# Edge aggregations in pairs of steps, and the mix stage in another order

## The chip, the cores and the metric

The kernel runs as one program on one core of a Trainium2 chip. The metric is the device time of one execution in microseconds (us). The engines are TensorE (PE, with its weight loads as PEld), VectorE (DVE), ScalarE (ACT), GpSimd (POOL) and the sync engine (SP), which here only issues transfers. They run their own instruction lists and meet at semaphores.

## What is computed

Two layers of a graph network over 6250 nodes of 256 channels and 100000 edges: message passing, a token mixer and a mixture of experts in each. The change touches two pieces of the first layer. The weighted aggregation over edges is done twice:

```python
h = jax.nn.relu(x @ w1 + b1)
msg = ew[:, None] * h[src]
agg = jax.ops.segment_sum(msg, dst, num_segments=x.shape[0])
h = agg @ w2 + b2
return jax.nn.relu(_bn(h, g, b))
```

The mix takes what these give (z), the normalised input xn and a matrix kv that was made earlier. It is followed by the router of the first experts:

```python
# x + _L0_gnn_ref(xn, ...) + _L0_mix_ref(xn[None], ...)[0], then
mu = jnp.mean(x, axis=-1, keepdims=True)
var = jnp.mean(jnp.square(x - mu), axis=-1, keepdims=True)
xn = (x - mu) * jax.lax.rsqrt(var + EPS) * gamma + beta
logits = jnp.einsum('bsd,de->bse', xn, Wr) + br
top_vals, top_idx = jax.lax.top_k(logits, K)
```

Beside both runs a piece of the second layer that needs nothing from the first: `sum3d`, the sum of 128 edge attributes per source node (`segment_sum(edge_attr, src)`).

## The kernel before

The kernel is a row of stages with a barrier of all engines between them. Nodes stand in 49 tiles of 128 rows (the last has 106).

**Aggregation** (`aggregate`, called as "a1" and "a2"). The edges, sorted by target, are cut into 832 steps of 128. For a step POOL issues one indirect DMA (L622) that gathers 128 rows of h_d into `msg`; DVE makes a 128x128 matrix `pick` (L635) that holds the edge's weight where its target is; PE multiplies the two in four passes of 128x128 (L671; an fp32 matmul shows as two) into a PSUM bank `part`; DVE adds the bank to the columns of the target tile in `acc` (L649), whose place comes from a register. 13 steps are a window, four windows a turn of the loop. A window's gathers come in parts of 3, 4, 3 and 3 steps (`PARTS`), with one semaphore for each part. Three semaphores tie the engines, all of them step by step: `pick_ready`, `summed` (PE is done with a step) and `added` (DVE is). POOL waits before each part until the steps up to 14 before the part's end are summed (`LEAD`). Picks are made 8 steps ahead. After the seventh step of most windows (b == 6) DVE also makes one batch of one-hot matrices for a count (L723, 128x2048 bf16, and L725, 128x1024), which PE multiplies at the end of that window (L755).

**Mix stage** (`mix_and_gate_stage`, "mg"). It works on pairs of tiles. On DVE a pair goes through: `stats` (mean and variance of x), `apply` (xn), `mix` (four passes that make x1, then x1's mean and variance), `second_norm`, `third_norm` (y), `take_logits`. ACT takes the square roots (L936) and copies transposed tiles out of PSUM; PE transposes xn and z and multiplies xn with kv (`turn_xn`, `mix`), transposes y and multiplies it with the router's weights (`turn_y`, `score`). Each engine's list is written out by hand over p = 0 to 23, and `asked_at` holds the order in which the roots are asked for.

**The edge sums beside it** (`sums`, class EdgeSums). Each pair of the mix stage also serves one group of 8 chunks of 128 edges: DVE compares keys (`make_equal`, L342) and chooses target rows for the group before (`choose_rows`, L351 to L357), PE sums (L369), ACT evicts (L379), and POOL issues 8 indirect DMAs that add the sums in memory (`scatter`, L397). POOL starts a group when its rows are chosen; ACT may evict a group when POOL has passed the third chunk after the group four before it. In the mix stage POOL scatters 25 groups, the first of which is ready when the stage begins.

Of the kernel before, what the change touches and what calls it, by code (L numbers as in the profile page):

```python
# [9 lines left out]
ALU = mybir.AluOpType  # L10
# [24 lines left out]
def ds(start, n):  # L35
    return bass.ds(start, n)
# [520 lines left out]
def aggregate(k, tag, table, src_i, rel, weight, first_row, acc, counts, first_batch, clear=None):  # L557
# [3 lines left out]
    R = BANKS - 1  # L561
# [3 lines left out]
    AHEAD = 8  # L565
# [3 lines left out]
    with ExitStack() as c:  # L569
# [8 lines left out]
        pick = [sb(f"pick{b}", [P, P]) for b in range(K)]  # L578
        part = [c.enter_context(nc.psum_tensor(f"{tag}_part{b}", [P, 4, P], F32)) for b in range(BANKS)]
        idx_ready, pick_ready = sem("idx_ready"), sem("pick_ready")  # L580
# [3 lines left out]
        block = c.enter_context(nc.Block())  # L584

# [9 lines left out]
        def _(act):  # L595
            def indices(n, h):
                act.wait_ge(summed, n * K + K)
                nc.scalar.copy(idx[h][:], src_i[:, ds(n * K, K)]).then_inc(idx_ready, 1)  # L598
# [6 lines left out]
            def window(n, i, h):  # L605
                indices(n + 2, (h + 2) % W)
# [5 lines left out]
        def _(pool):  # L612
            pool.sem_inc(summed, 2 * D)

            def window(n, i, h):
                pool.wait_ge(idx_ready, n + 1)
                for first, last in zip(PARTS, PARTS[1:]):
                    pool.wait_ge(summed, n * K + (last + 2 * D - LEAD))
# [8 lines left out]
        def _(dve):  # L627
# [5 lines left out]
            def make_pick(s, slot):  # L633

                nc.vector.tensor_scalar(pick[slot][:], k.ramp[:], rel[:, ds(s, 1)], weight[:, ds(s, 1)],  # L635
                                        ALU.is_equal, ALU.mult).then_inc(pick_ready, 1)

            for b in range(AHEAD):
                make_pick(b, b)

            def window(n, i, h):
# [16 lines left out]
        def _(pe):  # L658
            pe.sem_inc(added, R)
            counts.tensor_start(pe)  # L660

            def window(n, i, h):
                for b in range(K):
# [4 lines left out]
                    pe.wait_ge(pick_ready, s + 1)  # L668
                    pe.wait_ge(added, s + 1)
                    for half in (0, 1):  # L670
                        mm = nc.tensor.matmul(part[b % BANKS][:, half, :],  # L671
                                              msg[(h % 2) * K + b][:, half * P:(half + 1) * P],
                                              pick[b][:], start=True, stop=True)
                    mm.then_inc(summed, 1)
# [874 lines left out]
def mix_and_gate_stage(k, ctx, tag, z, kv, x1_d, y_d, hots, weights, sums, first):  # L1549
# [6 lines left out]
    with ExitStack() as c:  # L1556
# [26 lines left out]
        for p in range(PAIRS + 1):  # L1583
            asks += [(p, 2)] + ([(p + 1, 0), (p + 1, 1)] if p < PAIRS else [])
# [2194 lines left out]
```

## Time and profile before

| | us |
|---|---|
| median of 3 runs | 6283.83 (6282.88 to 6290.9) |
| the profiled execution's own time | 6292.87 |
| its span | 6291.1 |
| DVE busy | 3065.1 (49%) |
| PE busy | 3769.4 (60%) |
| POOL busy | 4322.8 (69%) |
| aggregation a1, first to last gather | 495.65 to 1588.08 |
| aggregation a2, first to last gather | 1891.55 to 2963.07 |
| mix stage, DVE's first to last instruction | 3110.43 to 3550.12 |

Positions are counted from the span's start. Since the stages follow one another at barriers, the time is a sum over stages, and each has its own limit; a share of the whole span says little. The time that a stage gives back is the time by which its last engine ends earlier.

### The profile page before, as it was taken

The numbers are of one execution on the slowest core, as the hardware profiler recorded it, in microseconds if no ns is written. First come the engines' busy times: TensorE is split into PE (matmuls) and PEld (weight loads), VectorE is DVE, ScalarE is ACT, GpSimd is POOL, SyncE is SP. The second block draws the span as 40 slices with busy tenths as digits, with TensorE's granted clock in tenths as the row PEclk, the third lists the DMA queues.
The fourth block names the chain that finished last, engine by engine and source line by source line (L and its number), as shares of the span: only waits on it lengthen the run. The fifth ranks groups of instructions, "written<-read, shape, count | busy, mean of one in ns | idle before, by whom it ended". The sixth has DMA issues, their size and how long they took to land. (4 is left out here: it accounts for less than half of the span.)

```text
span 6291.1 us, 72663 instructions
## 1 busy us (share of the span) xinstructions
PE 3769.4 (60%) x19025; PEld 3205.6 (51%) x19025; DVE 3065.1 (49%) x8150; ACT 927.8 (15%) x2358; POOL 4322.8 (69%) x3891
## 2 busy tenths in 40 slices
PE   3776666666485656666455339978787974273400
PEld 2555556665355555555255238866556763262300
DVE  4445666666426566565477776535462211021027
ACT  1220000000310000000322113333432211011100
POOL 2886777777577777776577667875345777777762
PEclk7667887878777788778655569999868987686755
DMA  6775333333463333333477747868333222121126
GB/s 188 136 133 189 101 101 100 101 102 101 74 126 106 102 103 103 102 103 93 82 137 140 186 116 159 168 125 237 96 108 93 52 58 45 23 58 38 32 70 206
DMA packets 691170, 691.16 MB, mean 110 GB/s; under 512 B 97292, under 2 KB 608872, under 8 KB 690076
## 3 DMA queue, kind: packets, MB, share of 16 engines
q0 software_dynamic: 244480, 323.25, 25.4%
q1 hardware_dynamic: 424416, 320.93, 17.0%
q10 hardware_dynamic: 21948, 43.73, 1.8%
q14 instruction: 256, 2.10, 0.1%
q8 instruction: 70, 1.15, 0.1%
HBM read 483.85 MB, written 203.71 MB: 109 GB/s over the span
## 5 line engine op out<-in xcount | busy, mean ns | idle before, releaser
L622 POOL DMA_INDIRECT a_msg<-h_d,a_idx x1664 | 1652.5, 993 | 546.1 <-issue 457.2
L397 POOL DMA_INDIRECT sums_d<-ss_total,ss_row_i x784 | 1269.5, 1619 | 518.0 <-issue 354.4
L671 PE MATMUL a_part<-a_pick,a_msg 128*128 128x128 f32 x6656 | 1143.8, 339 | 790.8 <-DMA a_msg<-h_d,a_idx 439.3
L671 PEld LDWEIGHTS a_part<-a_pick,a_msg 128*128 128x128 f32 x6656 | 1048.3, 246 | 886.4 <-DVE a_pick L635 712.7
L3314 POOL DMA_INDIRECT es_edge<-gat_rows_d,el_idx x1024 | 988.2, 965 | 326.6 <-issue 291.2
L649 DVE TENSOR_TENSOR acc<-acc,a_part 128x256 f32 x1664 | 700.4, 421 | 837.4 <-PE a_part L671 691.9
L635 DVE TENSOR_SCALAR a_pick<-ramp,conv_rel,conv_weight 128x128 f32<-128x128 f32 x1680 | 623.2, 372 | 1.5
L2362 PE MATMUL e_yp<-e_w,e_hid 128*128 128x256 f32 (+1 forms) x1568 | 359.4, 386 | 413.6 <-ACTq L2326 413.6
L2362 PEld LDWEIGHTS e_yp<-e_w,e_hid 128*128 128x128 f32 (+1 forms) x1568 | 302.7, 194 | 458.2 <-ACTq L2326 415.2
L2350 PE MATMUL e_hp<-e_xT,e_w 128*128 128x256 f32 (+1 forms) x1600 | 352.5, 376 | 17.2 <-DMA e_w<-in_L_ffn_W 17.2
L2304 DVE TENSOR_TENSOR e_y<-e_yp,e_b 128x512 f32<-128x512 f32 (+1 forms) x100 | 68.1, 681 | 579.0 <-PE e_yp L2362 576.5
L598 ACT COPY a_idx<-conv_src 128x13 int32 (+1 forms) x132 | 26.6, 204 | 2092.2 <-PE a_part L671 2041.5
L2350 PEld LDWEIGHTS e_hp<-e_xT,e_w 128*128 128x128 f32 x1600 | 300.5, 191 | 57.6 <-issue 17.3
L3348 DVE TENSOR_TENSOR es_edge<-es_edge,es_a_dst 128x768 f32<-128x768 f32 (+1 forms) x6 | 5.2, 869 | 556.1 <-DMA es_edge<-gat_rows_d,el_idx 556.0
L342 DVE TENSOR_TENSOR ss_equal<-ss_key_row,ss_key 128x1024 f32<-128x1024 f32 x98 | 119.5, 1220 | 224.8 <-PE in_sums L369 119.9
L2324 ACT ACTIVATE e_hid<-e_hp,e_b1c 128x256 f32<-128x256 f32 (+1 forms) x400 | 154.9, 470 | 478.9 <-PE e_hp L2350 478.0
L2106 PE MATMUL e_yp<-e_wd,e_hid 128*128 128x256 f32 x896 | 207.6, 386 | 1.0 <-DVEq L2188 1.0
L2096 PE MATMUL e_hp<-e_xT,e_wu 128*128 128x256 f32 x896 | 205.1, 382 | 2.8 <-DVE e_wu L2160 2.1
L2106 PEld LDWEIGHTS e_yp<-e_wd,e_hid 128*128 128x128 f32 x896 | 169.7, 194 | 23.0 <-issue 1.3
L2096 PEld LDWEIGHTS e_hp<-e_xT,e_wu 128*128 128x128 f32 x896 | 167.4, 192 | 24.5 <-DVE e_wu L2160 2.4
L2978 POOL DMA_INDIRECT gm_zi<-biased_d,gm_in_i x49 | 50.0, 1021 | 136.9 <-DVE gm_t L3231 90.5
L1997 POOL DMA_INDIRECT y_rows_d<-dp_y,assigned x98 | 104.9, 1070 | 54.0 <-issue 28.9
(502 smaller groups left out, 5829.3 us busy)
## 6 DMA issues: line engine op xcount, KB each, us to landing
ss_key_row<-keys_d SPq DMA_DIRECT2D x98, 512.0 KB, 5.5
ss_pay<-in_edge_attr SPq DMA_DIRECT2D x97, 512.0 KB, 6.2
a_msg<-h_d,a_idx POOLq DMA_INDIRECT x1664, 2.8
experts_d<-e_y SPq DMA_DIRECT2D x96, 256.0 KB
cb_y<-experts_d SPq DMA_DIRECT2D x48, 512.0 KB, 5.1
es_edge<-gat_rows_d,el_idx POOLq DMA_INDIRECT x1024, 2.4
y_rows_d<-node_h ACTq DMA_DIRECT2D x28, 512.0 KB
e_xs<-y_rows_d SPq DMA_DIRECT2D x56, 256.0 KB, 3.5
```

The costliest lines, as they stand in the source:

```text
L342: self.nc.vector.tensor_tensor(self.equal[b % 2][:], self.key_row[b][:], self.key[:, ds(n * B, B)].unsqueeze(2).broadcast_to([P, B, P]), A ...
L397: nc.gpsimd.indirect_dma_start(self.out_d[q], bass.IndirectOffsetOnAxis(ap=self.row_i[n % 4][:, j:j + 1], axis=0), self.total[n % 4][:, j, ...
L622: nc.gpsimd.indirect_dma_start(msg[(h % 2) * K + b][:], None, table, bass.IndirectOffsetOnAxis(ap=idx[h][:, b:b + 1], axis=0)).then_inc(ga ...
L635: nc.vector.tensor_scalar(pick[slot][:], k.ramp[:], rel[:, ds(s, 1)], weight[:, ds(s, 1)], ALU.is_equal, ALU.mult).then_inc(pick_ready, 1)
L649: nc.vector.tensor_tensor(acc[:, :, ds(at[b], P)], acc[:, :, ds(at[b], P)], part[b % BANKS][:, 0:2, :], ALU.add).then_inc(added, 1)
L671: mm = nc.tensor.matmul(part[b % BANKS][:, half, :], msg[(h % 2) * K + b][:, half * P:(half + 1) * P], pick[b][:], start=True, stop=True)
L2096: mm = nc.tensor.matmul(hp[u][:, j, :], wu[u][:, (ci * H + j) * P:(ci * H + j + 1) * P], xT[u][:, ci, :], start=ci == 0, stop=ci == 1)
L2106: mm = nc.tensor.matmul(yp[:, a, :], hid[u][:, j, a * P:(a + 1) * P], wd[u][:, j * C:(j + 1) * C], start=j == 0, stop=j == H - 1)
L2324: nc.scalar.activation(hid[e % 2][:, j, 0:w], hp[e % 2][:, j, 0:w], ACT.Gelu, bias=b1[:, e * H + j:e * H + j + 1])
L2350: mm = nc.tensor.matmul(hp[e % 2][:, j, 0:w], w1[:, e, ci, j * P:(j + 1) * P], xT[u][:, ci, 0:w], start=ci == 0, stop=ci == 1)
L2362: mm = nc.tensor.matmul(yp[e % 2][0:r, a, :], hid[e % 2][:, j, a * P:a * P + r], w2[:, e, j, :], start=j == 0, stop=j == H - 1)
L3314: nc.gpsimd.indirect_dma_start(self.edge[:, j, :], None, self.table, bass.IndirectOffsetOnAxis(ap=self.idx[:, j:j + 1], axis=0)).then_inc( ...
```

## The change

In `aggregate` two steps make a pair. They share a bank (four sums of 128x128), PE signals `summed` once for both, DVE waits once, adds both and signals `added` once. `pick_ready` is gone: picks are made 6 pairs (12 steps) ahead into 7 pairs of buffers, and `added` tells PE that they are there. DVE no longer waits for its own `added` before an add; it drains its pipeline after each step. The 12 picks of the start are all made before PE begins. POOL's and ACT's waits are the same ones, rounded up to whole pairs. In the mix stage the next pair's `stats`, `apply` and `mix` stand ahead of the present pair's `second_norm`, `third_norm` and `take_logits`, with ACT's and PE's lists to match.

```diff
-    R = BANKS - 1
     K = 13
     D = 2 * K
     W = 4
-    AHEAD = 8
+    AHEAD = BANKS - 1
+    TURN = W * K // 2
...
-        pick = [sb(f"pick{b}", [P, P]) for b in range(K)]
+        pick = [[sb(f"pick{b}{half}", [P, P]) for half in (0, 1)] for b in range(BANKS)]
...
+        def place(h, b):
+
+            return divmod(h % 2 * K + b, 2)
+
+        def pairs_done(i, h, steps):
+
+            return i * TURN + (D + (h * K + steps + 1) // 2)
...
-                    pool.wait_ge(summed, n * K + (last + 2 * D - LEAD))
+                    pool.wait_ge(summed, pairs_done(i, h, last - LEAD))
...
-            for b in range(AHEAD):
-                make_pick(b, b)
+            for b in range(2 * AHEAD):
+                made = make_pick(b, b // 2, b % 2)
+            made.then_inc(primed, 1)
...
-                    dve.wait_ge(summed, s + (1 + 2 * D))
-                    dve.wait_ge(added, s + R)
+                    u, half = place(h, b)
+                    if half == 0:
+                        dve.wait_ge(summed, pairs_done(i, h, b + 2))
                     nc.vector.tensor_tensor(acc[:, :, ds(at[b], P)], acc[:, :, ds(at[b], P)],
-                                            part[b % BANKS][:, 0:2, :], ALU.add).then_inc(added, 1)
-                    make_pick(s + AHEAD, (b + AHEAD) % K)
+                                            part[u % BANKS][:, 2 * half:2 * half + 2, :], ALU.add)
+                    made = make_pick(s + 2 * AHEAD, (u + AHEAD) % (D // 2), half)
+                    if half:
+                        made.then_inc(added, 1)
+                    dve.drain()
...
-                    pe.wait_ge(pick_ready, s + 1)
-                    pe.wait_ge(added, s + 1)
...
+                    u, half = place(h, b)
+                    if half == 0:
+                        pe.wait_ge(added, i * TURN + ((h * K + b) // 2 + 1))
...
-                    mm.then_inc(summed, 1)
+                    if half:
+                        mm.then_inc(summed, 1)
...
             for p in range(PAIRS):
+                both(stats, p + 1)
                 both(second_norm, p)
-                both(stats, p + 1)
+                both(apply, p + 1)
                 both(third_norm, p)
-                both(apply, p + 1)
                 serve(first + p)
+                both(mix, p + 1)
                 both(take_logits, p)
-                both(mix, p + 1)
...
+                each(copy_z, p + 1)
+                each(root_of(0), p + 1)
                 each(root_of(2), p)
-                each(root_of(0), p + 1)
-                each(copy_z, p + 1)
+                each(copy_xn, p + 1)
                 each(copy_y, p)
-                each(copy_xn, p + 1)
                 serve(first + p)
...
+                each(turn_xn, p + 1)
+                each(mix, p + 1)
                 each(turn_y, p)
-                each(turn_xn, p + 1)
                 each(score, p)
-                each(mix, p + 1)
                 serve(first + p)
```

PE's list in the mix stage, one turn of its loop before. L1795 turns y, L1778 turns the next xn, L1802 is the score, L1786 and L1788 are the next pair's mix, L369 the edge sums:

```order
L1795 MATMUL mg_turned<-ident,mg_y 128x128 x4
L1778 MATMUL mg_turned<-ident,mg_xn 128x128 x4
L1802 MATMUL mg_turned<-mg_wr,mg_yT 128x8 x4
L1786 MATMUL mg_turned<-ident,mg_zc 128x128 x2
L1788 MATMUL mg_mixed<-kv,mg_xnT 128x128 x2
L1786 MATMUL mg_turned<-ident,mg_zc 128x128 x2
L1788 MATMUL mg_mixed<-kv,mg_xnT 128x128 x2
L369 MATMUL mg_sums<-ss_pay,ss_equal 128x130 x8
```

The same turn in the changed kernel (line numbers are 17 higher there):

```order
L1795 MATMUL mg_turned<-ident,mg_xn 128x128 x4
L1803 MATMUL mg_turned<-ident,mg_zc 128x128 x2
L1805 MATMUL mg_mixed<-kv,mg_xnT 128x128 x2
L1803 MATMUL mg_turned<-ident,mg_zc 128x128 x2
L1805 MATMUL mg_mixed<-kv,mg_xnT 128x128 x2
L1812 MATMUL mg_turned<-ident,mg_y 128x128 x4
L1819 MATMUL mg_turned<-mg_wr,mg_yT 128x8 x4
L369 MATMUL mg_sums<-ss_pay,ss_equal 128x130 x8
```

The mix of the next pair has moved from behind the transposes of y and the score to ahead of both.

DVE's list in the mix stage before, from the last pass of y to the first pass of the next mix:

```order
L1705 TENSOR_TENSOR mg_y<-mg_y,mg_beta 128x256 x2
L1656 RECIPROCAL mg_st<-mg_st 128x1 x2
L1659 TENSOR_SCALAR mg_xn<-mg_x,mg_st 128x256 x2
L351 TENSOR_SCALAR ss_row_f<-ss_key,ss_rest 128x8
L354 SCALAR_TENSOR_TENSOR ss_row_f<-ss_total,ss_bound,ss_row_f 128x8
L357 TENSOR_SCALAR ss_row_i<-ss_row_f,ss_rest 128x8
L342 TENSOR_TENSOR ss_equal<-ss_key_row,ss_key 128x1024
L1711 TENSOR_TENSOR mg_logits<-mg_turned,mg_br 128x8 x2
L1677 TENSOR_TENSOR mg_t<-mg_turned,mg_xn 128x256 x2
```

And in the changed kernel, from xn (L1676) on:

```order
L1676 TENSOR_SCALAR mg_xn<-mg_x,mg_st 128x256 x2
L1673 RECIPROCAL mg_st<-mg_st 128x1 x2
L1676 TENSOR_SCALAR mg_y<-mg_t,mg_st 128x256 x2
L1719 TENSOR_TENSOR mg_y<-mg_y,mg_gamma 128x256 x2
L1722 TENSOR_TENSOR mg_y<-mg_y,mg_beta 128x256 x2
L351 TENSOR_SCALAR ss_row_f<-ss_key,ss_rest 128x8
L354 SCALAR_TENSOR_TENSOR ss_row_f<-ss_total,ss_bound,ss_row_f 128x8
L357 TENSOR_SCALAR ss_row_i<-ss_row_f,ss_rest 128x8
L342 TENSOR_TENSOR ss_equal<-ss_key_row,ss_key 128x1024
L1694 TENSOR_TENSOR mg_t<-mg_turned,mg_xn 128x256 x2
```

Between xn and the mix that reads its product stood three rows of the edge sums, the comparison and the logits; now the whole of `third_norm` stands there too, and the logits are behind the mix.

## Rows read from the trace of the kernel before

**Rows 1.** The page's costliest groups: busy, mean ns, idle before, releasers.
```profile
L622 POOL DMA_INDIRECT a_msg<-h_d,a_idx x1664 | 1652.5, 993 | 546.1 <-issue 457.2
...
L649 DVE TENSOR_TENSOR acc<-acc,a_part 128x256 f32 x1664 | 700.4, 421 | 837.4 <-PE a_part L671 691.9
```

**Rows 2.** Durations of the gathers (min/median/max ns), from the view of their tile.
```profile
L622 POOL DMA_INDIRECT a_msg<-h_d,a_idx x1664: 942/946/2014, 495.7 to 2963.1; - x185
...
DMA to landing us min/median/max: 2.6/2.8/7.3
```

**Rows 3.** POOL's busy time in the gathers of each aggregation, by windows.
```profile
537.00:1589.10 1052.10, 806.80 (x806) 0.80 0.35 102
1891.50:2964.10 1072.60, 819.34 (x832) 0.81 0.36 103
```

**Rows 4.** Timeline of one window of a1: start us, us, engine, [idle before <-releaser].
```profile
1000.31 0.95 POOL L622 DMA_INDIRECT a_msg<-h_d,a_idx  x1 [0.30 <-issue]
...
1005.31 1.00 POOL L622 DMA_INDIRECT a_msg<-h_d,a_idx  x1 [0.30 <-PE a_part L671]
...
1006.98 3.44 PE L671 MATMUL a_part<-a_pick,a_msg 128*128 128x128 f32 x16 [2.02 <-DMA a_msg<-h_d,a_idx]
1007.87 0.94 POOL L622 DMA_INDIRECT a_msg<-h_d,a_idx  x1 [0.30 <-issue]
...
1010.65 0.42 DVE L649 TENSOR_TENSOR acc<-acc,a_part 128x256 f32 x1
1010.77 1.42 PEld L671 LDWEIGHTS a_part<-a_pick,a_msg 128*128 128x128 f32 x12 [0.54 <-DVE a_pick L635]
...
1010.99 0.37 DVE L635 TENSOR_SCALAR a_pick<-ramp,conv_rel,conv_weight 128x128 f32<-128x128 f32 x1
1011.24 1.22 DVE L723 TENSOR_TENSOR a1c_one_lo<-ramp,gd_lo 128x2048 bf16<-128x2048 bf16 x1
1011.62 1.66 POOL L622 DMA_INDIRECT a_msg<-h_d,a_idx  x1 [0.30 <-issue]
```

**Rows 5.** Another meeting of the same two instructions, timeline of a2.
```profile
1924.27 1.22 DVE L723 TENSOR_TENSOR a2c_one_lo<-ramp,gd_lo 128x2048 bf16<-128x2048 bf16 x1
1924.30 2.00 POOL L622 DMA_INDIRECT a_msg<-h_d,a_idx  x1 [0.30 <-issue]
```

**Rows 6.** Drains behind the count batches: duration ns, first and last start.
```profile
L727 DVEq DRAIN  x113: 1919/1942/2371, 518.0 to 2960.3; - x113
```

**Rows 7.** Timeline of POOL near the start of a1.
```profile
537.08 0.94 POOL L622 DMA_INDIRECT a_msg<-h_d,a_idx  x1 [8.22 <-ACT a_idx L598]
```

**Rows 8.** Timeline of one pair of the mix stage.
```profile
3200.95 1.22 DVE L342 TENSOR_TENSOR ss_equal<-ss_key_row,ss_key 128x1024 f32<-128x1024 f32 x1
...
3201.81 1.78 POOL L397 DMA_INDIRECT sums_d<-ss_total,ss_row_i  x1 [2.25 <-DVE ss_row_i L357]
...
3202.49 0.17 DVE L1711 TENSOR_TENSOR mg_logits<-mg_turned,mg_br 128x8 f32<-128x8 f32 x1 [0.24 <-PE mg_turned L1802]
...
3205.14 0.76 DVE L1677 TENSOR_TENSOR mg_t<-mg_turned,mg_xn 128x256 f32<-128x256 f32 x2 [2.49 <-PE mg_mixed L1788]
...
3205.97 0.76 DVE L1680 SCALAR_TENSOR_TENSOR mg_t<-mg_t,mg_xn 128x256 f32<-128x256 f32 x2
...
3209.91 0.35 DVE L1656 RECIPROCAL mg_st<-mg_st 128x1 f32<-128x1 f32 x2 [0.30 <-ACT mg_st L936]
...
3222.24 0.75 DVE L1677 TENSOR_TENSOR mg_t<-mg_turned,mg_xn 128x256 f32<-128x256 f32 x2 [2.49 <-PE mg_mixed L1788]
```

**Rows 9.** POOL in the mix stage, timeline: its second group of scatters.
```profile
3133.24 1.79 POOL L397 DMA_INDIRECT sums_d<-ss_total,ss_row_i  x1 [7.76 <-issue]
```

**Rows 10.** POOL's busy time in the mix stage's scatters from there, by windows.
```profile
3133.00:3541.00 408.00, 306.39 (x192) 0.60 0.71 137
```

**Rows 11.** Timeline of DVE at the end of the mix stage.
```profile
3532.33 0.16 DVE L1656 RECIPROCAL mg_st<-mg_st 106x1 f32<-106x1 f32 x1 [1.28 <-ACT mg_st L936]
...
3549.92 0.20 DVE L1866 TENSOR_TENSOR weights<-mg_gs 128x49 f32<-128x49 f32 x1
```

More of the change, by code:

```diff
@@ L577, in aggregate @@
         msg = [sb(f"msg{b}", [P, C]) for b in range(D)]
-        pick = [sb(f"pick{b}", [P, P]) for b in range(K)]
+        pick = [[sb(f"pick{b}{half}", [P, P]) for half in (0, 1)] for b in range(BANKS)]
         part = [c.enter_context(nc.psum_tensor(f"{tag}_part{b}", [P, 4, P], F32)) for b in range(BANKS)]
-        idx_ready, pick_ready = sem("idx_ready"), sem("pick_ready")
+        idx_ready, primed = sem("idx_ready"), sem("primed")
         gathered = [[sem(f"gathered{h}{g}") for g in range(4)] for h in (0, 1)]
@@ L596, in indices @@
             def indices(n, h):
-                act.wait_ge(summed, n * K + K)
                 nc.scalar.copy(idx[h][:], src_i[:, ds(n * K, K)]).then_inc(idx_ready, 1)
@@ L605, in window @@
             def window(n, i, h):
+                act.wait_ge(summed, pairs_done(i, h, -K))
                 indices(n + 2, (h + 2) % W)
@@ L612, in _ @@
         def _(pool):
-            pool.sem_inc(summed, 2 * D)
+            pool.sem_inc(summed, D)
             def window(n, i, h):
@@ L631, in _, with make_pick @@
             regs = [dve.alloc_register(f"{tag}_tile{b}") for b in range(K)]
-            def make_pick(s, slot):
-                nc.vector.tensor_scalar(pick[slot][:], k.ramp[:], rel[:, ds(s, 1)], weight[:, ds(s, 1)],
-                                        ALU.is_equal, ALU.mult).then_inc(pick_ready, 1)
-            for b in range(AHEAD):
-                make_pick(b, b)
+            def make_pick(s, u, half):
+                return nc.vector.tensor_scalar(pick[u % BANKS][half][:], k.ramp[:], rel[:, ds(s, 1)],
+                                               weight[:, ds(s, 1)], ALU.is_equal, ALU.mult)
+            for b in range(2 * AHEAD):
+                made = make_pick(b, b // 2, b % 2)
+            made.then_inc(primed, 1)
             def window(n, i, h):
@@ L658, in _ @@
         def _(pe):
-            pe.sem_inc(added, R)
+            pe.sem_inc(added, AHEAD)
             counts.tensor_start(pe)
+            pe.wait_ge(primed, 1)
             def window(n, i, h):
@@ L667, in window @@
                         pe.wait_ge(gathered[h % 2][g], (i * 2 + (h // 2 + 1)) * (16 * (PARTS[g + 1] - b)))
-                    pe.wait_ge(pick_ready, s + 1)
-                    pe.wait_ge(added, s + 1)
[L670 to L673, printed above, removed]
-                    mm.then_inc(summed, 1)
+                    u, half = place(h, b)
+                    if half == 0:
+                        pe.wait_ge(added, i * TURN + ((h * K + b) // 2 + 1))
+                    for side in (0, 1):
+                        mm = nc.tensor.matmul(part[u % BANKS][:, 2 * half + side, :],
+                                              msg[(h % 2) * K + b][:, side * P:(side + 1) * P],
+                                              pick[u % BANKS][half][:], start=True, stop=True)
+                    if half:
+                        mm.then_inc(summed, 1)
                 due = counts.due(i, h, TURNS)
@@ L1582, in mix_and_gate_stage @@
         asks = [(0, part) for part in (0, 1)]
-        for p in range(PAIRS + 1):
-            asks += [(p, 2)] + ([(p + 1, 0), (p + 1, 1)] if p < PAIRS else [])
+        for p in range(PAIRS):
+            asks += [(p + 1, 0), (p, 2), (p + 1, 1)]
+        asks.append((PAIRS, 2))
         asked_at, so_far = {}, 0
```

## Prediction, made before the changed kernel ran

> **What bounds the kernel now.** The stages stand behind barriers, so I read for each changed stage which engine never waits. First the costliest groups [rows 1]: the 1664 gathers keep POOL busy for 1652.5 us and it idles 546.1 us before them, 457.2 of it "issue", which is time in which it waited for nothing. DVE sits idle for 837.4 us before its adds and has room. In the timeline of one window [rows 4] POOL's gathers start 1.25 us apart, 0.946 us busy and 0.30 us issue, and the one that waits for PE's sums (1005.31, releaser L671) also comes after 0.30, so it waited for nothing. The only longer gap of either aggregation is the 8.22 us near the start of a1, which ends with ACT's index copy [rows 7]; the change doesn't touch what ACT does there. So POOL bounds both aggregations, step for step. What it loses is in the spread of durations [rows 2, 3]: 806.80 + 819.34 = 1626.1 us for 1638 gathers, against 1638 x 0.946 = 1549.5, so 76.6 us are lost.
>
> They are lost to the 113 count batches [rows 6]. A gather that starts x us after DVE's L723 began is longer by 1.09 - x: x = 0.38 gives 1.66 - 0.95 = 0.71 [rows 4], x = 0.03 gives 2.00 - 0.95 = 1.05 [rows 5], and an edge scatter that starts 0.86 after L342, which is as long, takes 0.23 more [rows 8]. The gather already under way when L723 begins keeps its 0.95. 76.6 / 112 batches in those windows is 0.68 each, so on average a gather starts 0.41 after the batch.
> The Trainium skill (SBUF — State Buffer, "Who interferes with whom") has the cause: VectorE and GpSimd share one pair of SBUF ports, whoever issues first keeps it for its whole instruction and the other blocks. By that rule and by the rows the price depends on order alone, and the trace agrees with it (0.71, 1.05 and 0.23 us).
>
> In the mix stage one pair takes 3222.24 - 3205.14 = 17.10 us [rows 8]. POOL idles 2.25 us in it, for rows that DVE chooses, so POOL is not the limit. DVE has three waits: 2.49 us for the mix's product, 0.24 for the logits, 0.30 for a root. It carries everything else, so the round DVE to PE to DVE is the limit, at 17.10 - 3.03 = 14.07 us of work plus these waits.
>
> **The aggregations, part by part.** The same gathers, matmuls, adds and picks run (four more picks at each start). The waits that go (picks for PE, `added` for DVE) are beside POOL's 1.25 us a step, and give nothing. Added are 832 drains in each. On DVE an add is followed by the pick 0.34 later and the next add 0.29 to 0.34 after that, overlapping; behind a drain the next instruction starts some 0.07 after the end of the last one, as the passes of the mix stage do (3205.97 behind 3205.14 + 0.76) [rows 8], so a step grows from about 0.63 to 0.75 us. 13 x 0.75 plus a batch of 2.3 is 12.1 us in a window of 13 x 1.25 + 0.7 = 16.9: still hidden. It would show from 1.1 us a step.
> POOL's own wait is now in whole pairs, at most one step later. The nearest row: the part that starts at 1000.31 needs steps up to the sixth (now the seventh) of the window before, which PE ended a window of 17 us before 1010.4, at 993.3 [rows 4]. That is 7 us to spare, so nothing. What is queued behind this wait is only the next gathers.
> The start: 12 picks instead of 8 before PE's first matmul is about 1 us on PE, 14 gathers behind POOL; nothing. The end: one pair's add after the last step, beside the count's last matmuls; nothing.
> What does move is when DVE comes to the batch, since this sets x. The batch stands behind the seventh step (b = 6). In odd windows that is now the second of its pair: both adds start when the sixth and seventh steps are summed, where before the sixth's was already behind it. From 1010.65 [rows 4] the batch would come 2 x 0.75 = 1.5 later, at 1012.15 instead of 1011.24. The gather at 1011.62 is then under way and free, and the next comes at 1012.87: x = 0.72, price 0.37. In even windows the seventh step shares a pair with the eighth, which is in the next part: its last gather starts at 1007.87, lands 2.8 later [rows 2], PE begins at 1010.77, has the step some 0.5 later, DVE adds at about 1011.5 and the batch starts at 1012.25: x = 0.62, price 0.47. A start at any moment of the 1.25 us cadence costs on average 1.09 squared / 2 / 1.25 = 0.48. The three agree well enough; I take 0.46 instead of 0.68, times 113: 25 us less. The bounds are zero and 1.05 a batch: 77 less to 42 more.
>
> **The mix stage.** The mixing matmuls of the next pair now run under `third_norm` (3.0 us on DVE) and the edge sums' rows (1.9 us); these and the next durations are starts and ends of the same instructions in the pair of which rows 8 are a part. From the start of second_norm, at 3209.91 before: xn is there after about 3.0 us, PE's transposes, ACT's copies and PE's mix (2.6) take it to 6.8, and DVE reaches the mix at 8.3. So the 2.49 us are covered with 1.5 to spare. The logits' 0.24 are covered by the mix, the root's 0.30 by the next stats and the logits. DVE could run at 14.07 us a pair. Late next is a second chain, from y through turn_y, copy, score and edge sums to ACT's last eviction, behind which the root for second_norm is queued on ACT: turn_y at 6.8, score done 9.5, sums and evictions 4.15 more, root 0.4 more, 14.05. The same again.
> But POOL needs longer. Its eight scatters of a group take 306.39 / 192 = 1.596 us each [rows 10] and 0.304 of issue: 15.20 us. So POOL becomes the limit, and I take it from there: its second group starts at 3133.24 [rows 9], since what DVE does before the first edge rows is only in another order. 24 groups x 15.20 = 364.8 us, end 3498.0. DVE is done earlier: first second_norm near 3125.1, 24 x 14.07 later 3462.8, and from there to the end it needs 3550.1 - 3532.3 = 17.8 [rows 11], 3480.6. DVE may lead POOL by some 27 us (ACT evicts up to three groups ahead), and leads at the end by 24 x 1.1, so it isn't held either. The stage ended with DVE at 3550.1: 52 us less. Bounds: with scatters at their undisturbed 1.55 us, 24 x 14.85 gives 60 less; with 1.619, the page's mean over all 784 of them, 48 less; and if the waits only change their names, nothing. I take 51, since barriers and first groups cost a little.
>
> **Sum.** 25 + 51 = 76 of the profiled execution's 6292.87 us: 6217. That execution is 9 us above the median of the runs shown, 6283.83; from the median it is 6208. I take 6210.
>
> **Rivals.**
> Drains that cost nothing. The Trainium skill (VectorE: DVE Perf Modes, "The DRAIN you can't avoid") says the pipe is flushed after each operation anyway, by which a drain adds no time. Rows speak against it: the pick at 1010.99 starts 0.34 after an add of 0.42. As a mechanism of this kernel: if a drained step takes no more than 0.63, the batch of odd windows starts at about 1011.9, x = 1.0, price 0.09; with 0.4 in the even ones the average is 0.22, and 113 x 0.46 = 52 us go instead of 25: 6181.
> The mix stage gives nothing: DVE's wait for the product becomes one of equal length for the root behind ACT's evictions. For it: both go round over ACT, whose list is blocked while it waits for PE's sums. Against it: that chain came out at 14.05, 3 us below today's 17.10. Only the aggregations gain: 6284 - 25 = 6259.
> Batches meet gathers worse: x near zero in both kinds of windows, 1.05 a batch, 42 us more; with the mix stage's 51 it is 6275. For it: many batches now sit in one narrow phase, so a shift moves them together.
> Slower: the handshake in pairs holds POOL. Place: POOL's wait before a part of gathers, 64 windows x 4 parts x 2. It decides once PE or DVE is over 7 us later than now. DVE would have to need more than 1.1 us a step, for instance if drain, register read and wait for a pair added 0.5 us. If a window then took 1 us more, 128 us are lost and 51 won: 6361. Against it: DVE idles 837.4 us before its adds [rows 1].
> The change doesn't do what it says, the orders being undone by a wait on one of the four slots: each slot's last user is two pairs back, so I give it little.
>
> **How the numbers follow.** Forecast (both parts gain, 6190 to 6235) 0.66; free drains or still luckier batches, under 6190, 0.10; mix stage gives little or nothing, 0.08; batches worse, up to 6275, 0.10; POOL held or another loss, above 6296, 0.04; undone 0.02. Two runs of this kernel can be told apart from about 0.2%, 12.6 us. A third of the worse batches lies within it and so does "undone". So faster 0.91, same 0.05, slower 0.04. The range of 8 in 10 takes most of the batches' spread (53 us less to 10 more) with the mix stage's 48 to 60: 6185 to 6245.
>
> **What would show it.** In the mix stage: the wait of 2.49 us before the mix's first pass gone, groups of eight scatters 15 to 15.5 us apart with no gap of 2.25, POOL's last scatter ending near 3498 less what a1 and a2 gave, DVE ending before it. If a wait of over 1 us on ACT's roots stands before second_norm, the second chain was undersized. In the aggregations: no gap over 0.31 us before a gather, gaps of DVE between steps grown by 0.12, and a mean gather of 0.978 instead of 0.993; if it is 1.00 or more my shift of the batch is wrong. The whole is wrong if POOL shows waits for L686 (PE) in the aggregations, or if the mix stage is still above 430 us.

## The result, and the profile after

The changed kernel takes 6354.54 us (median of 6 runs, 6350.85 to 6361.35), the kernel before 6284.16 beside it (6 runs, 6280.87 to 6290.9). The ratio is 1.0112, 95% interval 1.0099 to 1.0125: slower by 70 us, where 74 us less were forecast. The profiled execution of after took 6358.03 us, its span is 6356.3. Line numbers shift: the gather is L630, the add L659, the pick L643, PE's matmuls L686, the count batch L739 to L743 and its matmuls L771.

| stretch | before | after | difference |
|---|---|---|---|
| a1, first to last gather | 1092.4 | 1146.5 | +54.1 |
| a1's last gather to a2's first | 303.5 | 315.9 | +12.4 |
| a2, first to last gather | 1071.5 | 1113.9 | +42.4 |
| a2's last gather to the first scatter of the next stage | 18.3 | 25.3 | +7.0 |
| from there to the first indirect DMA of the dispatch stage (this holds the mix stage) | 584.2 | 541.6 | -42.6 |
| all the rest | | | -8.1 |

So the aggregations with their tails took 116 us more and the stretch with the mix stage gave back 43. The costliest groups of after, to be read against [rows 1] (same columns):

```profile
L630 POOL DMA_INDIRECT a_msg<-h_d,a_idx x1664 | 1633.2, 981 | 657.2 <-issue 446.9 <-PE a_part L686 175.8 <-ACT a_idx L605 34.6
...
L659 DVE TENSOR_TENSOR acc<-acc,a_part 128x256 f32 x1664 | 701.0, 421 | 855.1 <-issue 655.2 <-PE a_part L686 199.9
```

POOL's gathers are shorter, by 19 us in all, but its idle time is 111 us more, and what grew is a wait for PE's sums (48.7 us before, 175.8 now). DVE's idle time before its adds is the same size and of another kind: PE accounted for 691.9 of it before and for 199.9 now, and 655.2 is "issue", time in which DVE waited for nobody. Idle is not the same as free. The timeline of one window of a1 shows it (start us, us, engine; rows are left out where they repeat):

```profile
1020.21 0.42 DVE L659 TENSOR_TENSOR acc<-acc,a_part 128x256 f32 x1 [4.88 <-issue]
...
1021.06 0.42 DVE L659 TENSOR_TENSOR acc<-acc,a_part 128x256 f32 x1 [0.17 <-issue]
...
1022.01 0.42 DVE L659 TENSOR_TENSOR acc<-acc,a_part 128x256 f32 x1 [0.27 <-issue]
1022.34 0.34 DVE L643 TENSOR_SCALAR a_pick<-ramp,conv_rel,conv_weight 128x128 f32<-128x128 f32 x1
1022.85 0.42 DVE L659 TENSOR_TENSOR acc<-acc,a_part 128x256 f32 x1 [0.16 <-issue]
...
1026.62 0.95 POOL L630 DMA_INDIRECT a_msg<-h_d,a_idx  x1 [0.30 <-issue]
1026.63 1.24 DVE L739 TENSOR_TENSOR a1c_one_lo<-ramp,ed_lo 128x2048 bf16<-128x2048 bf16 x1 [0.28 <-issue]
...
1028.56 2.19 PE L771 MATMUL a1c_total<-a1c_one_hi,a1c_one_lo 128*128 128x64 bf16 x16 [5.97 <-DVEq L743]
...
1034.20 0.94 POOL L630 DMA_INDIRECT a_msg<-h_d,a_idx  x1 [2.41 <-PE a_part L686]
...
1037.78 0.42 DVE L659 TENSOR_TENSOR acc<-acc,a_part 128x256 f32 x1 [3.62 <-issue]
```

Behind every pick DVE stands still for 0.16 us in the second step of a pair and 0.27 in the first, so its adds start 0.84 and 0.95 us apart in turn. Between windows it stands still for 3.62 us and nothing that it waits for ended there: it loads the 13 tile offsets into registers. The same view of one line of DVE's queue gives that load's duration in ns (min/median/max):

```profile
L651 DVEq TENSOR_LOAD <-conv_tile_row x128: 1095/2945/13145, 503.8 to 3067.2; - x128
```

Add up a window from medians of a1: 11 steps of 0.92 on average, 3.11 over the count batch and 4.3 over the register load are 17.5 us, and a turn of four windows takes 71.6 with the loop's own end, 17.9 each. POOL's median turn is 71.7, the same pace. In a2 both take 17.5 us a window. DVE waits for nobody for long, so DVE is the bound, and the chain runs DVE, PE (which waits 5.97 us for the count batch here), POOL (2.41 us at a window's head). The same backlog stands at each aggregation's end: the last add comes 15.4 us behind the last gather, before 6.9. In the kernel before the same sum is 11 x 0.63 + 2.78 + 3.88 = 13.6 us under POOL's 17.0. The 3.88 us between two adds at a window's head are the register load there too, although the view names PE as the releaser:

```profile
1017.43 0.42 DVE L649 TENSOR_TENSOR acc<-acc,a_part 128x256 f32 x1
...
1021.32 0.42 DVE L649 TENSOR_TENSOR acc<-acc,a_part 128x256 f32 x1 [2.96 <-PE a_part L671]
```
```profile
L642 DVEq TENSOR_LOAD <-conv_tile_row x128: 1096/2947/13517, 508.3 to 2951.6; - x128
```

In the mix stage DVE's wait of 2.49 us [rows 8] is gone, and POOL runs through:

```profile
3299.93 1.22 DVE L342 TENSOR_TENSOR ss_equal<-ss_key_row,ss_key 128x1024 f32<-128x1024 f32 x1
3301.07 0.74 DVE L1694 TENSOR_TENSOR mg_t<-mg_turned,mg_xn 128x256 f32<-128x256 f32 x2
...
3313.99 1.22 DVE L342 TENSOR_TENSOR ss_equal<-ss_key_row,ss_key 128x1024 f32<-128x1024 f32 x1
```
```profile
3299.97 2.60 POOL L397 DMA_INDIRECT sums_d<-ss_total,ss_row_i  x1 [0.30 <-issue]
3302.88 1.55 POOL L397 DMA_INDIRECT sums_d<-ss_total,ss_row_i  x1 [0.31 <-issue]
...
3314.04 2.60 POOL L397 DMA_INDIRECT sums_d<-ss_total,ss_row_i  x1 [0.30 <-issue]
```

DVE's pairs now come 14.06 us apart here; one scatter that starts 0.04 or 0.05 us into DVE's comparison takes 1.05 us more. POOL's windows of the 24 groups, in answer to [rows 10]:

```profile
3244.30:3614.20 369.90, 310.53 (x192) 0.68 0.79 154
```

That is 15.4 us a group, 1.617 us a scatter.

### The profile page after: what moved, and what is told of

It is laid out like the page before. It is cut to its first block and busy times, and to the rows that moved or that the text cites. A ratio compares the mean times of both kernels' runs of the same rounds, so it can differ in the third digit from the quotient of the medians.

```text
span 6356.3 us, 69459 instructions
## 1 busy us (share of the span) xinstructions
PE 3700.5 (58%) x19025; PEld 3151.0 (50%) x19025; DVE 3126.5 (49%) x8158; ACT 925.2 (15%) x2358; POOL 4303.6 (68%) x3891
## 5 line engine op out<-in xcount | busy, mean ns | idle before, releaser
L630 POOL DMA_INDIRECT a_msg<-h_d,a_idx x1664 | 1633.2, 981 | 657.2 <-issue 446.9
L686 PE MATMUL a_part<-a_pick,a_msg 128*128 128x128 f32 x6656 | 1084.9, 334 | 263.3 <-DVE a_pick L643 211.6
L686 PEld LDWEIGHTS a_part<-a_pick,a_msg 128*128 128x128 f32 x6656 | 1030.7, 246 | 305.8 <-DVE a_pick L643 252.1
L659 DVE TENSOR_TENSOR acc<-acc,a_part 128x256 f32 x1664 | 701.0, 421 | 855.1 <-issue 655.2
L643 DVE TENSOR_SCALAR a_pick<-ramp,conv_rel,conv_weight 128x128 f32<-128x128 f32 x1688 | 611.8, 364 | 2.5
L771 PE MATMUL a1c_total<-a1c_one_hi,a1c_one_lo 128*128 128x64 bf16 x1024 | 140.3, 308 | 396.8 <-DVEq L743 396.8
L771 PEld LDWEIGHTS a1c_total<-a1c_one_hi,a1c_one_lo 128*128 128x128 bf16 x1024 | 123.1, 149 | 409.9 <-DVEq L743 409.9
L771 PE MATMUL a2c_total<-a2c_one_hi,a2c_one_lo 128*128 128x64 bf16 x784 | 107.5, 308 | 288.6 <-DVEq L743 288.6
L771 PEld LDWEIGHTS a2c_total<-a2c_one_hi,a2c_one_lo 128*128 128x128 bf16 x784 | 94.3, 149 | 300.2 <-DVEq L743 300.2
L342 DVE TENSOR_TENSOR ss_equal<-ss_key_row,ss_key 128x1024 f32<-128x1024 f32 x98 | 119.6, 1220 | 221.4 <-PE in_sums L369 119.3
```

Of the source, the lines that this page charges most:

```text
L630: nc.gpsimd.indirect_dma_start(msg[(h % 2) * K + b][:], None, table, bass.IndirectOffsetOnAxis(ap=idx[h][:, b:b + 1], axis=0)).then_inc(ga ...
L643: return nc.vector.tensor_scalar(pick[u % BANKS][half][:], k.ramp[:], rel[:, ds(s, 1)], weight[:, ds(s, 1)], ALU.is_equal, ALU.mult)
L686: mm = nc.tensor.matmul(part[u % BANKS][:, 2 * half + side, :], msg[(h % 2) * K + b][:, side * P:(side + 1) * P], pick[u % BANKS][half][:] ...
L771: mm = self.nc.tensor.matmul(self.total[:, q * NHI:(q + 1) * NHI], self.one_lo[q][:, :, j], self.one_hi[q][:, :, j], start=False, stop=Fal ...
```

## Experiments

Two theories of the aggregations stood against each other. T1: DVE's own 13 steps have grown past POOL's pace. T2: the waits in whole pairs, with the count batch in the loop, hold POOL whatever DVE's speed. The kernel before took 6284 us in the first runs and 6290 to 6296 in those below, so ratios to it, and not times, are compared across runs.

**The two parts apart.** One kernel takes the new `aggregate` alone, one the new order of the mix stage alone.

> The two aggregations in pairs alone; the mix stage stands in its old order. From the stretches of the two profiles the aggregations with what lies behind them cost 116 us more and the mix stage gave back 43, so if the two parts do not touch each other this kernel takes 6284 + 116 = about 6400 us (6385 to 6412). Both theories of the aggregations (T1: VectorE's own window of 13 steps is now longer than GpSimd's; T2: the waits in pairs and the count batch hold GpSimd) say this. If the mix stage's new order had cost something in the aggregations, or the pairs had helped the mix stage, it would be elsewhere.

> The mix stage's new order alone, the aggregations stepwise as before. Expected 6284 - 43 = about 6241 us (6233 to 6250), the mix stage's stretch 412 us as in the changed kernel. If the stretch is longer than that, part of the gain hung on the aggregations' new form.

Aggregations alone: 6399.66 us, ratio 1.0164 (1.0147 to 1.0181). Mix order alone: 6240.72 us, 0.9915 (0.9898 to 0.9931), with the stretch of 541 us that the changed kernel has. Both times are as expected. By the ratios the mix order is worth 53 us, some 10 more than expected, and the pairs cost 103. Together they make 1.0079, with some 0.0024 of doubt, where the whole change measured 1.0112 with 0.0013. By times instead of ratios the parts add up (6400 less 44 is 6356). I read it as a drift of the kernel before between the two series of runs; an effect of the one part on the other of up to 0.003 is not excluded.

**Drain or handshake.**

```diff
+                    dve.wait_ge(stepped, s + 1)
                     nc.vector.tensor_tensor(acc[...], acc[...], part[...], ALU.add)
+                        .then_inc(stepped, 1)
...
-                    if half:
-                        made.then_inc(added, 1)
-                    dve.drain()
+                    make_pick(...).then_inc(added, 1)
```

> The changed kernel, pairs and all, but in place of VectorE's drain at the end of each step a wait before each add for the add before it, through a semaphore of VectorE's own, as the kernel before had it. T1 (VectorE's throughput): the add-to-add interval falls from 0.90 to about 0.65 us, VectorE's window from 17.5 to some 14.5 us, GpSimd bounds again without waits at the head of a window, and the time is 6354 - 116 - 19 = about 6220 us (6205 to 6245). T2 (the waits in pairs, the count batch and the lead of 14 hold GpSimd): the waits stay, 6340 to 6360 us.

6277.42 us, ratio 0.9974 (0.9961 to 0.9987). DVE's steps fell to 0.60 us and POOL's waits of 0.9 to 3 us went (behind the first gather of each aggregation there are three gaps over 0.36 us in both together, 73 in the changed kernel). So T2 has fallen: POOL's, PE's and DVE's waits in pairs are still there (PE's counts picks in place of pairs of them). But the ratio is 0.006 above that of the mix order alone, 37 us, and above T1's number too. From a1's first gather to a2's last it takes 15 us more than the mix order alone, in the mix stage 7, and the other 13 lie in the rest of the span. In the aggregations it is the gathers themselves that are longer (the mix order alone has 1655.2 us of them, mean 995 ns):

```profile
L631 POOL DMA_INDIRECT a_msg<-h_d,a_idx x1664 | 1668.4, 1003 | 536.2 <-issue 474.3 <-PE a_part L686 35.6 <-ACT a_idx L605 26.3
```

Some take up to 2.75 us, where the worst before was 2.01 [rows 2]. That is taken up below.

**The register load.** The same pairs and drains, with

```diff
             made.then_inc(primed, 1)
+            dve.reg_load(regs, first_row[0:1, 0:K])
+            at = [dve.snap(r, ...) for r in regs]
             def window(n, i, h):
-                dve.reg_load(regs, first_row[0:1, ds(n * K, K)])
-                at = [dve.snap(r, ...) for r in regs]
```

> The changed kernel with its drains, but VectorE's registers with the 13 tile offsets are loaded once ahead of the loop and not at each window's start, so that all windows add into the first window's tiles. T1: VectorE's window loses some 3.5 of its 17.5 us and falls under GpSimd's 16.9, GpSimd's waits go: 6354 - 116 - 19 = about 6220 us (6205 to 6245). T2: nothing of the handshake changes, 6340 to 6360 us.

6242.04 us, ratio 0.9910 (0.9894 to 0.9927). POOL's waits are gone, drains and pairs are in. But the steps went to 0.75 and 0.85 as well, so register work of each step, some 0.09 us, went with the load, and this kernel doesn't price the load alone. The next one does:

```diff
-                dve.reg_load(regs, first_row[0:1, ds(n * K, K)])
+                if h % 2 == 0:
+                    dve.reg_load(regs, first_row[0:1, ds(n * K, D)])
```

> The changed kernel with its pairs and drains, but the tile offsets are loaded by 26 at every second window's start in place of 13 at each. If the register load is mostly a fixed time, VectorE's two windows take 35 - 3 = 32 us, 16.0 each, under GpSimd's 16.9: the ratio is that of the kernel that loads once, about 0.991. If the load's time goes by its registers, the window stays at 17.5 us and the ratio at 1.011.

6289.73 us, ratio 0.9992 (0.9981 to 1.0003): between the two, so neither forecast came. The load's line in DVE's queue:

```profile
L652 DVEq TENSOR_LOAD <-conv_tile_row x64: 2067/5804/8824, 505.1 to 2976.6; - x64
```

26 registers take 5.80 us where 13 take 2.95, so 0.22 us a register and hardly a fixed part: my expectation that the load is fixed was wrong. The Trainium skill (Runtime: NRT & Kernel Launch, "Instruction fetch mechanics") gives some 200 ns a register, in bulk too, for the runtime's own loads from HBM; this load of the kernel reads a tile in SBUF, and the trace has 0.22 for it. Half the loads of twice the size should then have changed nothing. What was gained is at the loop's end, where DVE in the changed kernel takes 1.3 us more than over the other three boundaries, and here nothing more. A turn's four boundaries sum to 16.9 us (1.22 + 7.26 + 1.20 + 7.22) against some 18.5, and 32 turns of 1.6 us are 52 us of the 65 by which its time is shorter (75 by the ratios). Why the loop's end costs nothing beside the longer load is open.

**The drain without pairs, and the batch's place.**

```diff
                     make_pick(s + AHEAD, (b + AHEAD) % K)
+                    dve.drain()
```

> The aggregations of the kernel before, stepwise signals and all, with one drain of VectorE added behind each step's pick matrix, and the mix stage in its new order (whose own worth is 0.9915 of the kernel before). No pairs are in it. If it is the drain that fills VectorE's window (T1), a step takes about 0.85 to 0.90 us in place of 0.62, the window 17 to 17.5 us against the 16.9 that GpSimd needs, and the time is some 50 to 110 us above that of the new mix order alone: ratio to the kernel before 0.999 to 1.010. If the drain costs only together with pairs, or if something else in the pairs made the 0.90, the ratio stays near 0.9915.

6584.26 us, ratio 1.0460 (1.0443 to 1.0478): 340 us above the mix order alone, at least three times what I expected. Its timeline of DVE:

```profile
1000.31 0.34 DVE L635 TENSOR_SCALAR a_pick<-ramp,conv_rel,conv_weight 128x128 f32<-128x128 f32 x1
1000.98 0.42 DVE L649 TENSOR_TENSOR acc<-acc,a_part 128x256 f32 x1 [0.34 <-issue]
1001.32 0.34 DVE L635 TENSOR_SCALAR a_pick<-ramp,conv_rel,conv_weight 128x128 f32<-128x128 f32 x1
1002.00 0.42 DVE L649 TENSOR_TENSOR acc<-acc,a_part 128x256 f32 x1 [0.34 <-issue]
```

A step takes 1.02 us, a window 19.7. The gap behind the drain goes by what stands between it and the add: 0.34 with the two waits of the stepwise form, 0.27 with the pair's one wait, 0.16 with none, and 0.07 with none and no register work in the kernel that loads once. Without a drain the same two waits cost some 0.03 us at most (steps of 0.63 in the kernel before, of 0.60 with DVE's own wait alone). So a drain is cheap only by itself. These gaps fit a reading in which it lays bare what the queue would have done beside the running instruction; each is read from another kernel, and none changes one wait alone. And it is the drain, not the pairs, that costs: the pairs made it cheaper, by 0.1 us a step.

```diff
-                    if b == K // 2 and due:
+                    if b == 1 and due:
```

> The changed kernel with VectorE's count batch behind step 1 of a window and not behind step 6. VectorE's instructions per window are the same, TensorE gets the count batch 5 steps sooner. T1: the window stays at 17.5 us and the time within 15 us of the changed kernel's, ratio 1.009 to 1.013. T2, that TensorE's wait for the batch is what holds GpSimd: the waits at a window's head go and the ratio falls to 1.000 or under.

6359.68 us, ratio 1.0097 (1.0080 to 1.0114), POOL's pace 17.9 and 17.5 us a window: unchanged, as T1 had it. T2 has fallen a second time.

**What the count batch costs.** From here on all edits stand on the new mix order.

```diff
-        nc.vector.tensor_tensor(self.one_lo[q][:], self.k.ramp_16[:], lo[...], ALU.is_equal)
-        nc.vector.tensor_tensor(self.one_hi[q][:], self.k.ramp_16[:, 0:NHI, :], hi[...], ALU.is_equal)
+        for made, wide, of in ((self.one_lo[q], P, lo), (self.one_hi[q], NHI, hi)):
+            for j in range(0, wide, 32):
+                nc.vector.tensor_tensor(made[:, j:j + 32, :], self.k.ramp_16[:, j:j + 32, :],
+                                        of[...], ALU.is_equal)
```

> The new mix order alone (0.9915 of the kernel before), with the count batch's two comparisons cut in pieces of 128x512, four for the low digit and two for the high one, the same elements in all. In the kernel before a gather that starts x us into the 1.22 us comparison ends about 0.9 us after that comparison, 49 + 34 us of such lengthening in the two aggregations. If a gather waits for the end of the one instruction it meets, pieces of some 0.33 us leave at most 0.2 us per meeting: the lengthening falls to some 15 to 30 us, ratio 0.982 to 0.987. If it waits for the whole row of such comparisons, it grows to up to 1.8 us a meeting and the ratio goes to 0.995 to 1.000.

6206.13 us, ratio 0.9858 (0.9842 to 0.9875), as expected. The gathers' excess (here and below the busy time of all 1664, less 1664 x 0.946) fell from 81 us to 24, mean gather 960 ns for 995. So here a gather waits for the end of the one instruction that it meets, and the price of a comparison to POOL is set by the length of its pieces and not by their sum.

The two aggregations give 56 us back, the whole kernel only 33 to 36. The stretch with the mix stage, where nothing was edited, takes 548 us in place of 541, since more of its scatters start at the head of DVE's comparison (the longest 2.61 us in both, the mean of the last 192 is 1.65 for 1.62), and the stages behind it take 13 more. The kernel with DVE's own wait, its mix stage unedited too, has 548 as well. I read this as the work of the moment at which a stage starts; no run tests it.

The same cut in the kernel with pairs and DVE's own wait:

> The changed kernel with its pairs, VectorE's wait for its own last add in place of the drain, and the count batch in pieces. It differs from the kernel with the new mix order and the batch in pieces (0.9858) in the pairs alone. GpSimd bounds both at 1.25 us a gather, so if pairs of signals are worth nothing to it, the ratio is 0.984 to 0.988. If they shorten the aggregations in some way that the lengthened gathers hid so far, it is under 0.984; if pairs cost something apart from the drain, over 0.990.

6259.35 us, ratio 0.9952 (0.9936 to 0.9968): the pairs do cost something apart from the drain, 0.0094, 59 us. It is in the gathers (101 us of excess, 24 in the one above). Two meetings in this kernel's trace, first DVE and POOL at 1075, then at 890:

```profile
1075.66 0.42 DVE L661 TENSOR_TENSOR acc<-acc,a_part 128x256 f32 x1 [0.33 <-PE a_part L686]
1076.00 0.34 DVE L644 TENSOR_SCALAR a_pick<-ramp,conv_rel,conv_weight 128x128 f32<-128x128 f32 x1
1076.26 0.41 DVE L661 TENSOR_TENSOR acc<-acc,a_part 128x256 f32 x1
1076.59 0.34 DVE L644 TENSOR_SCALAR a_pick<-ramp,conv_rel,conv_weight 128x128 f32<-128x128 f32 x1
1076.85 1.43 DVE L741 TENSOR_TENSOR a1c_one_lo<-ramp,gd_lo 128x512 bf16<-128x512 bf16 x4
1078.19 0.75 DVE L741 TENSOR_TENSOR a1c_one_hi<-ramp,gd_hi 128x512 bf16<-128x512 bf16 x2
```
```profile
1076.84 2.94 POOL L631 DMA_INDIRECT a_msg<-h_d,a_idx  x1 [0.30 <-issue]
```
```profile
890.88 0.42 DVE L661 TENSOR_TENSOR acc<-acc,a_part 128x256 f32 x1 [0.87 <-PE a_part L686]
891.21 0.34 DVE L644 TENSOR_SCALAR a_pick<-ramp,conv_rel,conv_weight 128x128 f32<-128x128 f32 x1
891.47 1.43 DVE L741 TENSOR_TENSOR a1c_one_lo<-ramp,ed_lo 128x512 bf16<-128x512 bf16 x4
```
```profile
891.52 1.19 POOL L631 DMA_INDIRECT a_msg<-h_d,a_idx  x1 [0.30 <-issue]
```

In both a gather starts at the head of a batch in six pieces. At 891.52 it slips in after the first piece. At 1076.84 it is let in only behind all six, 2 us later. What differs is DVE's last add: behind a wait in the one, back to back with the step before it in the other. Of the 113 batches of the trace 40, whose last add had waited, cost the gathers 0.26 us each on average, and the 73 others 1.18 (the expectation below counts 41 and 74). The costly ones lie in odd windows, where the batch's step is the second of its pair: 1.3 and 1.2 us on average there, 0.3 in even ones.

Back to back alone isn't enough, though. In the kernel without pairs above, the last add of 69 batches ran without a wait too, and those cost 0.19 us each (4 of them over 0.8, the longest gather 2.06), the 44 others 0.23. What the pairs add to it is open. A drain ahead of the batch was tried:

```diff
                     if b == K // 2 and due:
+                        dve.drain()
                         counts.vector_batch(dve, *due)
```

> The kernel with pairs, VectorE's own wait and the count batch in pieces (ratio 0.9952), with one drain of VectorE ahead of each count batch. In that kernel's trace a gather met by a batch was longer by 1.17 us on average where VectorE had run the last add without a wait (74 batches) and by 0.26 where it had waited for it (41), so my reading is that instructions already queued back to back leave a gather no gap between the pieces. If so the drain brings all 113 to about 0.3: 104 - 35 = some 70 us less, ratio 0.983 to 0.987, and pairs are worth nothing beside stepwise signals (0.9858). If the pairs lengthen gathers for another reason, the ratio stays at 0.993 to 0.997.

6196.43 us, ratio 0.9847 (0.9832 to 0.9862). Excess 22 us, and the gathers of its trace:

```profile
L631 POOL DMA_INDIRECT a_msg<-h_d,a_idx x1664: 940/946/1207, 491.8 to 2906.4; - x185
```

The longest is 1.21 us instead of 3.04. So the drain takes the long meetings away, whatever makes them. Pairs without drains in the step, with one drain per count batch, stand level with stepwise signals (0.9858): the pairs as such are worth nothing here.

**The best version.** The comparison that delays the mix stage's scatters, cut in four in the same manner, and the drain ahead of the count batch on top of it:

```diff
+        for j in range(0, B, 2):
+            made = self.nc.vector.tensor_tensor(self.equal[b % 2][:, j:j + 2, :], self.key_row[b][:, j:j + 2, :], ...)
+        made.then_inc(self.equal_made, 1)
```

> The kernel with the new mix order and the count batch in pieces (ratio to the kernel before 0.9858), with the comparison that picks the edge rows' groups, 128x1024 in 1.22 us, cut in four pieces of 128x256 as well. In the stages with edge sums POOL's 784 scatters lose 784 x (1.619 - 1.551) = 53 us to it in the kernel before, about one of 1.05 us in each group of eight. If a scatter, like a gather, waits for the end of the one instruction that it meets, most of that goes, and where GpSimd bounds (the mix stage's 24 groups at 15.40 us) the time goes with it: 15 to 40 us less, ratio 0.979 to 0.984. If only bfloat16 comparisons hold a DMA's issue so, or all pieces of a row together do, nothing changes: 0.985 to 0.987.

> The kernel with the new mix order and both comparisons in pieces (ratio 0.9831), with one drain ahead of each count batch. There 87 batches whose last add ran without a wait cost 0.23 us each, 8 of them over 0.8, and 29 others 0.24, so the drain can only take away the 8: some 7 us of 6180, ratio 0.981 to 0.984, inside what can be told from no change.

6180.35 us, ratio 0.9831 (0.9814 to 0.9848), and with the drain 6181.55 us, 0.9819 (0.9806 to 0.9833). The first gave 17 us by its ratio, at the low end, and the intervals of 0.9858 and 0.9831 overlap. In the trace the mix stage's longest scatter is 1.81 us in place of 2.61, and a group takes 15.2 us. The stretch is 537 us for 548, but with the comparison whole and the batch whole it was 541, so 7 of the 11 us may be the starting moment again, and no more than 4 are shown to be the cut's.

The expectation also had the cause of most of the scatters' loss wrong. Over all 784 scatters 43 us over 1.551 are left, of 64 with the comparison whole. 28 of these lie in the first experts' stage, where it was 31 before the cut, so the comparison isn't what lengthens the scatters there.

The drain can't be told from none by the times, though the gathers' excess fell from 28 to 15 us where 7 were expected. Both kernels beat the kernel before by 1.7 to 1.8%.

## Why the prediction was wrong

- **Which engine bounds.** The forecast's step that failed is that of DVE's window: "13 x 0.75 plus a batch of 2.3 is 12.1 us". It measured 17.5. Two terms are behind the 5.4 us. The step was 0.92 and not 0.75 (2.2 us): I took the gap behind a drain from the mix stage's passes [rows 8], where no wait and no register stands behind it. And the register load was put at nothing, where it takes 3.3 us in each window, before as after (2.95 of them the load itself). It stood in the trace of before as 3.88 us between two adds at each window's head, and I took DVE's idle time for waiting for PE. Own wait in place of the drain (0.9974) and a load once (0.9910, with 0.09 us of register work gone from each step as well) each took POOL's waits away, so the two together filled the window.
- **Neither term alone was enough.** With the load and my 0.75 the window is 13 x 0.75 + 2.2 + 3.4 = 15.4, with 0.92 and no load 14.2, both under POOL's 16.9. The threshold that I gave, 1.1 us a step, was (16.9 - 2.3) / 13; with the load it is 0.87. That my number came 0.12 under the threshold, and the true one 0.05 over, is why a term of 0.17 us cost 103 us.
- **The slower rival** had the place (POOL's wait before a part, PE or DVE late), the point ("if drain, register read and wait for a pair added 0.5 us"; it was 0.3) and by luck the time, 6361: its 1 us a window was assumed, and the windows grew by 0.9 us in a1 and 0.75 in a2. I argued it away with DVE's 837.4 idle microseconds [rows 1]. But that is 6.5 us for each of 128 windows, and 3.3 of them were the register load: a DVE in its queue's own work shows as idle, and the profile puts the whole gap down to PE, as in the row of 1021.32 above. What was really left is 17.0 - 13.6 = 3.4 us a window, and a drain in each of 13 steps takes 13 times 0.3.
- **The count batch** was nearly right in size: the excess over 0.946 went from 78 to 59 us, 19 less where 25 was forecast. It hung on phases that DVE's backlog has since moved, so the working doesn't stand. It also left out a term. A gather that starts 1.20 to 1.26 us after L723 meets the second comparison (L725) and is longer by 0.48 us in the trace of before, where 1.09 - x gives nothing. Meetings with the second comparison make up 8 of the 78 us before and 12 of the 59 after.
- **The mix stage** was right in mechanism and mostly in size: DVE's waits for the product gone, POOL the limit, 43 us less (54 by the ratio) for 51. A group took 15.40 us where 15.20 was forecast, since DVE's comparison now meets a scatter at its very start in some groups; 15.38 was the bound that I gave. That is 5 of the missing us. Another 5 lie behind the last scatter, from whose end it takes 20 us to the dispatch stage's first indirect DMA, where it took 16 from DVE's last instruction before.
- **Free drains** were not borne out: 0.3 us a step with pairs, 0.4 without. The rival drew on the Trainium skill (VectorE: DVE Perf Modes, "The DRAIN you can't avoid"), by which the pipe is flushed after each operation anyway; the same section says that a next operation that isn't held starts earlier, and the adds and picks overlap in the trace (0.63 us a step for 0.42 and 0.34).

## What to carry to other kernels

Before adding work to an engine that "idles", sum its whole window, instructions, batches and what its queue does in "issue" at the window's head, and compare the slack with the addition times the number of steps. Order DVE's own read-after-write with an instruction in between and a semaphore of its own, as the kernel before did: that wait was all but free, a drain was not. Where POOL issues DMAs without pause, cut DVE's long comparisons in pieces. If gathers still grow longer than one piece, try one drain ahead of the row of pieces: it gave 0.0105 with pairs, and nothing that the times show without them.

## What the runs showed of the hardware

- A gather or scatter that starts x us into a DVE comparison of 1.22 us is longer by 1.09 - x, f32 (2.60 for 1.55 us) and bfloat16 (2.00 for 0.95) alike. In the trace of before 96 of the 100 gathers that start up to 1.1 us into L723 follow this within 0.02 us; the 4 others start within 0.02 us of it and aren't lengthened at all. The Trainium skill (SBUF — State Buffer, "Who interferes with whom") says that a DVE instruction with two SBUF inputs contends with a GpSimd instruction that reads SBUF. The trace agrees: L342 and L723 are such instructions, and the gathers and scatters take their indices from tiles in SBUF (`a_idx`, `ss_row_i`). The same section infers that a `tensor_tensor` doesn't hold up descriptor generation; an indirect DMA's issue, at least, is held up. The prediction took from it that whoever issues first keeps the ports for its whole instruction. That is seen on one side only: a comparison that begins while a gather is under way takes 1.22 us as otherwise (1.24 where the gather began 0.01 or 0.02 us before it) and never starts later than DVE's last instruction ends.
- A row of six short comparisons can keep POOL out as a whole: in the kernel with pairs a gather was longer by up to 2.1 us, and by 1.18 on average where DVE's last add had run without a wait, against 0.26 where it had waited. In the kernel without pairs such rows cost 0.19. What makes the difference isn't shown; that one drain ahead of the row removes it is (longest gather 1.21 us).
- Behind a drain the gap before DVE's next add is 0.16 us with no semaphore wait, 0.27 with one and 0.34 with two; without a drain steps with both waits take 0.63 us and steps with one 0.60.
- A load of tile offsets into DVE's registers takes 0.22 us a register, 2.95 us for 13.
